# Relative-position table of one self-attention: added to the query-side scores by TensorE instead of VectorE

### What does this kernel compute?

```
qkv = (x @ qkv_w.T + qkv_b).reshape(B, T, 3, H, D)
...
att = jnp.einsum('bhtd,bhsd->bhts', q, k) / np.sqrt(D).astype(np.float32)
table = rel_pos_emb.reshape(2 * MAX_LEN - 1, H, D).sum(axis=-1)
pos = jnp.arange(T)
rel_idx = pos[:, None] - pos[None, :] + (MAX_LEN - 1)
bias = jnp.transpose(table[rel_idx], (2, 0, 1))
att = att + bias[None]
causal = pos[None, :] > pos[:, None]
att = jnp.where(causal[None, None], -jnp.inf, att)
att = jax.nn.softmax(att, axis=-1)
out = jnp.einsum('bhts,bhsd->bhtd', att, v)
```

### What was edited?

The VectorE addition of `relpos` to `s1` is taken out, with its semaphore, and the reduction reads `s1` itself. TensorE adds the `relpos` rows to `s1` ahead of its scores, four matmuls of 64x64 by 64x512 in float32 with a block of the identity as the stationary side, as it does for `s2`; the score matmuls of `s1` then accumulate on them. The buffer `s1` is free for the next tile when the reduction, not the addition, has read it.

```diff
@@ signals
-    if name == "L1_attn":
-        names += ["s1_added"]
@@ Part
         self.added = name in MASK_ROWS or name == "L1_attn"
-        self.added_first = name in MASK_ROWS
@@
-def first_read(c, it, back):
-
-    return "s1_added" if c.name(it, back) == "L1_attn" else "max_raw"
@@ query_scores
-                    start=not part.added_first, stop=not part.added_first or groups == high, tile_position=(32 * g, S * b))
+                    start=not part.added, stop=not part.added or groups == high, tile_position=(32 * g, S * b))
@@ scores_writable
         if score1 is not None:
-            after(pe, c, first_read(c, it, 4), it, 4)
+            after(pe, c, "max_raw", it, 4)
@@ attention_pe, step
         for bk in range(2):
-            if score1 is not None and score1.added_first:
+            if score1 is not None and score1.added:
                 add_rows(score1, k.s1, 0, bk)
             if score2 is not None and score2.added:
                 add_rows(score2, k.s2, 1, bk)
@@ attention_dve, step
             heads = k.s1.rearrange("p c (f h s) -> p c f h s", f=2, h=GH)
-            if soft.name == "L1_attn":
-                biased = k.probT[:, b3, :]
-                nc.vector.tensor_tensor(biased, k.s1.rearrange("p c n -> p (c n)"), k.relpos[:, :],
-                                        ALU.add).then_inc(soft.did["s1_added"], 1)
-                after(dve, c, "s1_added", it, 3)
-                heads = biased.rearrange("p (c f h s) -> p c f h s", c=2, f=2, h=GH)
             nc.vector.tensor_reduce(spread, heads, AX.X, ALU.max).then_inc(soft.did["max_raw"], 1)
```

### What does the profiler show before the change?

The page is one execution under the profiler, slowest core; times in us unless marked ns, Lnnn a source line. Parts: engine busy times, 40 slices in busy tenths (PEclk is TensorE's granted clock), DMA queues, the critical chain, the costliest instruction groups (busy, mean ns, idle before and its releaser), DMA issues. The chain is left out here.

```text
span 4736.2 us, 213458 instructions
## 1 busy us (share of the span) xinstructions
PE 3898.4 (82%) x83668; PEld 2680.8 (57%) x83668; DVE 3147.6 (66%) x11296; ACT 2119.4 (45%) x5929; POOL 2993.1 (63%) x4949
## 2 busy tenths in 40 slices
PE   8999976255799888567999987469879998889988
PEld 5766654133466666334666764345546766667766
DVE  4666668432688899796555656743336767888866
ACT  5765545011344555465566654022215543346632
POOL 6776632277566899597556751058877777777810
PEclk9999988555899988666999998779999999999999
DMA  3000002433100122100000002124331000000000
GB/s 97 6 12 21 20 27 58 79 63 61 41 0 0 31 39 40 26 0 1 1 0 19 23 18 59 37 57 79 71 65 33 0 15 16 17 9 1 0 13 24
DMA packets 380507, 139.55 MB, mean 29 GB/s; under 512 B 216486, under 2 KB 373238, under 8 KB 380054
## 3 DMA queue, kind: packets, MB, share of 16 engines
q1 hardware_dynamic: 345430, 107.60, 9.6%
q0 software_dynamic: 34816, 28.34, 4.2%
HBM read 91.46 MB, written 43.85 MB: 29 GB/s over the span
## 5 line engine op out<-in xcount | busy, mean ns | idle before, releaser
L1097 DVE TENSOR_REDUCE rowmax<-ps 128x16 f32<-128x1024 f32 x448 | 548.3, 1224 | 371.6 <-PE ps L695 370.8
L738 PE MATMUL ps<-v,probT 64*64 64x64 f32 x36864 | 769.3, 228 | 6.0 <-DVE o L1084 3.8
L713 PE MATMUL ps<-prob,kT 32*64 32x256 f32 x9216 | 753.1, 398 | 17.8 <-issue 12.3
L738 PEld LDWEIGHTS ps<-v,probT 64*64 64x64 f32 x36864 | 688.2, 141 | 79.9 <-issue 18.1
L915 ACT ACTIVATE probT<-ps 128x1024 f32<-128x1024 f32 x512 | 522.2, 1020 | 464.7 <-PE ps L713 464.5
L695 PE MATMUL ps<-kblock,qT 32*64 32x256 f32 x8192 | 705.3, 412 | 4.5 <-issue 3.7
L593 POOL TENSOR_TENSOR kblock<-kT,key_scale 128x512 f32<-128x512 f32 x576 | 599.5, 1041 | 22.0 <-ACT kT L880 11.5
L595 POOL TENSOR_TENSOR prob<-qT,key_scale 128x512 f32<-128x512 f32 x576 | 601.7, 1045 | 0.0
L569 POOL TENSOR_TENSOR vareps<-moments,eps 128x1 f32<-128x1 f32 x522 | 99.1, 190 | 616.4 <-DVE negmean L1027 616.4
L886 ACT ACTIVATE oT<-ps 128x128 f32<-128x128 f32 x512 | 142.3, 278 | 631.0 <-DVE v L1054 446.0
L695 PEld LDWEIGHTS ps<-kblock,qT 32*64 32x64 f32 x8192 | 220.2, 133 | 345.7 <-PE ps L695 208.7
(11 more groups left out here) (376 smaller groups left out, 9336.1 us busy)
## 6 DMA issues: line engine op xcount, KB each, us to landing
ctxT<-in_ctxT SPq DMA_DIRECT2D x256, 64.0 KB, 1.8
held<-in_g_w SPq DMA_DIRECT2D x16, 836.0 KB
ctxT<-in_ctxT SPq DMA_DIRECT2D x256, 32.0 KB, 1.9
table<-prob SPq DMA_DIRECT2D x32, 256.0 KB, 2.3
x_dram<-x_res SPq DMA_DIRECT2D x32, 256.0 KB, 2.3
x_res<-x_dram SPq DMA_DIRECT2D x16, 512.0 KB, 7.1
x_res<-in_x SPq DMA_DIRECT2D x8, 512.0 KB, 7.6
x_res<-in_e_w SPq DMA_DIRECT2D x64, 64.0 KB, 1.8
```

The lines of the kernel that those rows point to most:

```text
L713: mm = nc.tensor.matmul(out.rearrange("p (h s) -> p h s", h=GH), k.kT[rows, buf, S * b:S * b + S], k.qblock[rows, buf, :, S * b:S * b + S] ...
L738: mm = nc.tensor.matmul(k.ps_o[S * b:S * b + S, u, S * hh:S * hh + S], k.probT[rows, buf, at:at + S], k.v9[rows, buf, (HD + 1) * h:(HD + 1 ...
L1097: nc.vector.tensor_reduce(spread, heads, AX.X, ALU.max).then_inc(soft.did["max_raw"], 1)
```

### How fast was the old version?

| what | value |
|---|---|
| time, median of 3 runs (lowest, highest) | 4737.95 us (4734.18, 4742.32) |
| the profiled execution's own time | 4737.95 us |
| its span | 4736.2 us |
| mean granted TensorE clock | 0.885 |
| TensorE matmul busy | 3898.4 us (82%) |
| TensorE weight load busy | 2680.8 us (57%) |
| VectorE busy | 3147.6 us (66%) |
| ScalarE busy | 2119.4 us (45%) |
| GpSimd busy | 2993.1 us (63%) |

### Faster or slower?

Run time went up by 1.3%.

| what | before | after |
|---|---|---|
| time, median (lowest, highest) | 4736.07 us (4730.24, 4742.32), 4 runs | 4796.57 us (4789.66, 4809.24), 4 runs |
| ratio to before, 95% interval | | 1.0131 (1.0103 to 1.0158) |
| span of the profiled execution | 4736.2 us | 4790.9 us |
| TensorE matmul busy | 3898.4 us | 3961.2 us |
| VectorE busy | 3147.6 us | 3071.2 us |

The kernel became slower by about 60 us. VectorE has 76 us less to do, nearly 64 times its 1.23 us addition, and that bought nothing.

The account below looks back on a forecast made before the run. The prediction took TensorE's chain to bound the layer-1 self-attention: VectorE's saving counted nothing, and three rounds of row matmuls added 1.71 us a tile, 64 x 1.71 = 109 us, giving 4847 us, range 4785 to 4862.

Parts of the forecast that it names:

- likeliest case: Layer-1 self-attention, row matmuls on TensorE: three rounds, 1.71 us more a tile, 109 us in all, 4847 us; 6 in 10.
- the other case: Layer-1 self-attention: the eight float32 row matmuls run in two clean rounds, 0.86 us a tile, 55 us, 4793 us; 3 in 10.
- TensorE bounds the stage: Layer-1 self-attention: the TensorE chain is the period, busy 291.10 of 300 us, so added matmuls count in full.
- VectorE's 1.23 us lie off the path: Layer-1 self-attention: the VectorE addition removed, 1.23 us a tile, buys nothing, as VectorE waited 0.47 us for TensorE's scores.
- The sign: Whole kernel: slower, chance 0.95, against same 0.02 and faster 0.03.
- three rounds: Layer-1 row matmuls on TensorE: the second diagonal pair holds back the antidiagonal ones, 1.71 us more a tile, 109 us; 6 in 10.
- a round at 0.43 us per record: Table rows on TensorE: four matmuls sharing the array take about 0.43 us per record, 0.86 us for float32.
- the rounds of scores would no longer overlap: Layer-1 score matmuls on TensorE: no overlap of their rounds, 2.6 us more a tile, 4902 us; 1 in 10.
- The way to the other side: Layer-1 self-attention: VectorE's in-order queue is the real limit, up to 0.47 us a tile goes, 30 us, about 4708 us.

### Why was the prediction right in direction and range and wrong in its likeliest case?

The change moved the addition of a 128x1024 float32 table, in the layer-1 self-attention alone, from VectorE to four matmuls with an identity on TensorE. The time went from 4736.07 to 4796.57 us, ratio 1.0131 (1.0103 to 1.0158). The prediction said slower, with 4847 us as the likeliest time, 4793 us as the other likely one, and 4785 to 4862 us as the range. The measured time lies in that range because the range took in the other case, to which the prediction gave 3 in 10; the mechanism of its likeliest case did not occur. Below, relposT are the rows that TensorE adds to the second copy of the scores in both kernels, relpos those that the change makes it add to the first copy.

**Main cause.** TensorE's own chain sets the period of this stage, and the four float32 matmuls of 64x64x512 make it 0.90 us longer: 5.40 us a tile before, 6.30 us after, times 64 tiles 57.6 us. With the TensorE rows added and VectorE's pass kept as well, the tile took the same 6.30 us and the kernel 4798.78 us.

**Right: TensorE bounds the stage, and VectorE's 1.23 us lie off the path.** With the table added to the first score copy by neither engine, the tile stayed at 5.40 us and the kernel at ratio 0.9995 (0.9981 to 1.0009); the wait of VectorE for the scores grew from 0.47 to 1.62 us. The sign could be read beforehand from two rows: VectorE already waited for TensorE ahead of its pass, and TensorE was busy 291.10 of 300 us. In the layer-2 self-attention, which has no such pass, the tile took 4.96 us, and of the 0.44 us between the two 0.43 are the difference of their table rows on TensorE (0.97 and 0.54 us).

**Wrong: three rounds.** The prediction took the eight row matmuls, issued as diagonal, diagonal, antidiagonal, antidiagonal pairs of 64x64 quarters, to need three rounds, because the second diagonal pair would hold back the antidiagonal ones. That made 1.71 us a tile, 109 us in all, where 0.90 us was measured. The chip ran two rounds, one more than before. In the program the order is two relpos matmuls, two relposT, two relpos, two relposT; each leaves two records. The trace after the change shows it:

```profile
1403.19 0.26 PEld L678 LDWEIGHTS ps<-relpos,consts 64*64 64x64 f32 x8
...
1403.68 0.20 PEld L678 LDWEIGHTS ps<-relposT,consts 64*64 64x64 f32 x4 [0.23 <-issue]
```

All eight relpos loads stand in the first 0.26 us, and the first relposT loads come 0.43 us after the first relpos matmul, when its first record has gone through. The later relpos pair, whose quarters were free, passed the relposT pair that waited for busy ones. With the rows issued copy by copy (four relpos, then four relposT), so that nothing has to pass, the tile took 6.26 us against 6.30: the order was worth 0.04 us, not the 0.85 us of a round. The Trainium skill, TensorEngine Tiling (Array Packing), section Key Properties, says that different tiles (parts of the array, here the quarters) can load weights and multiply in parallel; the trace agrees, as four float32 matmuls with two records each took 0.86 us from the start of one copy's rows to the next, 0.43 us for each of the two records and not for each of the eight. The Trainium skill, TensorE: Matmul & The Clock Gate, section The mechanism, lets weight loads be pulled ahead but has matmuls start and end strictly in program order. This case's record of the matmuls differs: the eight relpos matmul records form one group from 1403.25 and the relposT ones begin at 1404.11, though two relposT matmuls stand between the relpos ones in the program.

Such passing could be read from the trace of the kernel before:

```profile
1404.04 0.45 PE L695 MATMUL ps<-kblock,qT 32*64 32x256 f32 x4
...
1404.07 0.32 PE L725 MATMUL ps<-mT,pick_bf 32*64 32x64 bf16 x16
...
1404.22 0.41 PE L713 MATMUL ps<-prob,kT 32*64 32x256 f32 x4
1404.31 0.39 PE L695 MATMUL ps<-kblock,qT 32*64 32x256 f32 x4
```

The four score matmuls of L695 stand ahead of L725 and L713 in the program, and each leaves two records. Their second records start at 1404.31, behind the first ones of L725 and L713, which use other rows of the array: records that had to wait did not hold back what came behind them. The prediction, which charged for the order, does not use these rows.

**A term read right for float32 and wrong for bfloat16.** The prediction put a round at 0.43 us per record, 0.86 us for float32; the changed kernel shows 0.86 us, and 0.04 more for the alternating order. It named bfloat16 rows beside it as eight records in two rounds, 0.54 us in all, and these two readings do not fit together: two rounds at 0.43 us would be 0.86 us, more than the 0.54 that the row shows. With bfloat16 rows in place of the float32 ones for the first score copy the tile took 5.61 us, 0.21 us more than before: a bfloat16 round is 0.21 us, a float32 round four times that. The Trainium skill, FP8 and Floating Point Precision, section TensorE Precision Notes, gives true float32 four passes through the array; the two measured rounds, 0.21 and 0.86 us, agree.

**The other cases.** That the rounds of scores would no longer overlap (1 in 10, 2.6 us more a tile, 4902 us) did not happen: from the first score matmul to the start of VectorE's work on the scores it is 1.48 us before and after the change. The way to the other side, about 4708 us if VectorE's queue were the limit, did not happen either: with no addition to the first copy at all, the tile stayed at 5.40 us.

### What carries over to other kernels?

Moving work from a busy engine to a busier one is priced by who waits for whom at the hand-over: here VectorE waited for TensorE, so its whole pass was free and the 0.90 us of new matmuls counted in full. A float32 addition through an identity on TensorE cost 0.90 us for 128x1024 elements at full clock, and an addition of as many bfloat16 elements 0.21 us (it held the mask without the position bias; whether the bias may be rounded so was not tried). Both made this stage longer, as TensorE bounds it. A gain is to be looked for only where VectorE is the limit and TensorE has room; no run here shows such a stage. To size packed matmuls, count what each quarter of the array has to stream, and look in the trace for whether free quarters are used ahead of order before charging for the order.

### What did the runs show that I had not expected?

- Matmuls and their weight loads for free 64x64 quarters ran ahead of earlier ones that waited for busy quarters: eight relpos loads within 0.26 us, with two relposT matmuls issued in their midst that loaded only at 1403.68 us and later. Issuing the rows copy by copy gave 0.04 us a tile.
- A bfloat16 round of four 64x64x512 matmuls added 0.21 us to the chain, a float32 round 0.86 us.
- Score matmuls that accumulate on rows already in the bank took no longer than those that start afresh: from the first score matmul to VectorE's work on the scores it is 1.48 us in both cases, and with bfloat16 rows the tile grew by the one round (0.21 us) and nothing else.
